# Scores of two heads side by side from three fp32r products, in a gated cross-attention and mixture-of-experts block

## What was changed

- Queries and keys are split into two fp32r parts (high and low) instead of three bf16 parts, and a score is three products (high·high, high·low, low·high): a contraction of 3 x 16 = 48 rows, 50 with the shift. Two heads stand on partitions 0 to 49 and 64 to 113 of the same stack, and their matmuls are issued one behind the other, each to a PSUM bank of its own.
- Pass A fills pairs of banks (one bank per head); one `reduce_max` covers both banks. The step's maxima are combined and transposed once, not per head; the shift goes through a bank of pass B and a DMA into the rows under the queries.
- Pass B's matmuls come as pairs of heads on a ring of 3 banks.
- The loop over steps is unrolled, and instructions come from one list of slots for all engines. A step's pass A runs ahead at an even rate across step bounds, 10 pairs ahead of the step.
- The product with the values is issued in two halves of 256 queries, with pass A and pass B in between; values are read in place, without the copy of a group.
- In the prologue three of four layer-norm chunks move from VectorE to GpSimd, weights are loaded from ScalarE's queue, and the splits are shorter.

```diff
-SPLIT = 6 * D
+HALF = 64
+SPLIT = 3 * D
 ROWS = SPLIT + 2
-Q_PARTS = [0, 0, 0, 1, 1, 2]
-K_PARTS = [0, 1, 2, 0, 1, 0]
+Q_PARTS = [0, 0, 1]
+K_PARTS = [0, 1, 0]
-FILLS = QT * HG * KC + HG
+FILLS = 2 * QT * KC
+LEAD = 10
+def slots():
...
+        row.append(("b", m, 0))
...
+        ahead(0)
...
+        if m:
+            row.append(("p", m - 1))
+        ahead(1)
+        row.append(("b", m, 1))
+        ahead(2)
+        if m:
+            row.append(("q", m - 1))
...
+        ahead(3)
...
-                nc.vector.reduce_max(piece_max[:, u, j:j + 1], ps_a[:, f % 4, 0:KPW[j]],
+                at_ = 2 * (pr % 2)
+                nc.vector.reduce_max(piece_max[:, s % 2, :, QT * w + t, j], ps_a[:, at_:at_ + 2, 0:KPW[j]],
                                      axis=AX.X).then_inc(a_reduced, 1)
...
-                    mm(ps_a[:, f % 4, 0:KPW[j]], queries(s, h, t * P, P, 0, SPLIT), keys(s, h, KP0[j], KPW[j], SPLIT),
-                       start=True, stop=True).then_inc(a_filled, 1)
+            def fill_a(pr):
+                s, w, t, j = pair_of(pr)
...
+                wait(pe, a_reduced, pr - 1)
+                for half in range(2):
+                    rows = slice(HALF * half, HALF * half + SPLIT)
+                    last = mm(ps_a[:, 2 * (pr % 2) + half, 0:KPW[j]], q_stack[rows, s % NC, w, t * P:(t + 1) * P],
+                              k_stack[rows, s // NC % 2, w, KP0[j]:KP0[j] + KPW[j]], start=True, stop=True)
+                last.then_inc(a_filled, 1)
...
+            def fill_b(m, w):
...
+                for half in range(2):
+                    h = 2 * half + w
+                    r = RING_AT["b", m, h]
+                    rows = slice(HALF * half, HALF * half + ROWS)
+                    wait(pe, b_emptied, r - BANKS + 1)
+                    mm(ps_b[0:KW[k], r % BANKS, :], k_stack[rows, s // NC % 2, w, k * P:k * P + KW[k]],
+                       q_stack[rows, s % NC, w, :], start=True, stop=True).then_inc(b_filled, 1)
...
+            def probs_times_v(m, n):
...
+                cols = slice(n * QC // 2, (n + 1) * QC // 2)
+                if n == 0:
+                    pe.wait_ge(b_emptied, RING_AT["b", m, HG - 1] + 1)
...
                 for h in range(HG):
-                    last = mm(ps_o[VW * h:VW * (h + 1), :], v_use[par][0:KW[k], k, h, :],
-                              probs[0:KW[k], (k + par) % 2, h, :], start=(k == 0), stop=(k == KT - 1))
-                last.then_inc(pv_done, 1)
+                    last = mm(ps_o[VW * h:VW * (h + 1), cols], v_all[0:KW[k], s // NC, k, h, :],
+                              probs[0:KW[k], m % 2, h, cols], start=(k == n == 0), stop=(k == KT - 1),
+                              skip_group_check=True)
+                if n:
+                    last.then_inc(pv_done, 1)
```

More of the change, by code:

```diff
@@ L48 @@
 KC = 4
-KP0 = [401 * j - max(0, j - 1) for j in range(KC)]
-KPW = [401] + [400] * (KC - 1)
-SPLIT = 6 * D
+KP0 = [0, 401, 801, 1201]
+KPW = [402, 400, 400, 400]
+KJ0 = [0, 402, 801, 1201]
+KJW = [402, 399, 400, 400]
+HALF = 64
+SPLIT = 3 * D
 ROWS = SPLIT + 2
+Q_PARTS = [0, 0, 1]
+K_PARTS = [0, 1, 0]
 VW = 32
@@ L81 @@
[L81 to L104, removed]
@@ L107, in projection_order @@
[L107 to L131, removed]
@@ L154, with ahead @@
                (12, 13), (None, None), (14, None), (None, None)]
+def slots():
+    out, done, shifts, full = [], FILLS + LEAD, 1, 0
+    for m in range(STEPS * KT):
+        s, k = m // KT, m % KT
+        row = []
+        def ahead(quarter):
+            nonlocal done
+            want = min(STEPS * FILLS, FILLS + LEAD + (4 * m + quarter + 1) * FILLS // (4 * KT))
+            while done < want:
+                row.append(("a", done))
+                done += 1
+        row.append(("b", m, 0))
+        if s == STEPS - 1 and LAST_PLACES[k][0] is not None:
+            row.append(("m", LAST_PLACES[k][0]))
+        ahead(0)
+        full += done == STEPS * FILLS
+        if shifts < STEPS and (done >= FILLS * (shifts + 1) + 4 or full == 3):
+            row.append(("s", shifts))
+            shifts += 1
+        if m:
[5 more added lines that the diff above has]
+            row.append(("q", m - 1))
+        if k == 0 and s:
+            row.append(("out", s - 1))
+        ahead(3)
+        if s == STEPS - 1 and LAST_PLACES[k][1] is not None:
+            row.append(("m", LAST_PLACES[k][1]))
+        out.append(row)
+    assert done == STEPS * FILLS and shifts == STEPS
+    return out
@@ new lines, with prologue_order @@
+LATER = ([(kind, 2 + a) for kind in "xq" for a in range(2)] + [("v", k) for k in range(KT)]
+         + [(kind, 2 * c + a) for c in range(2, NC) for kind in "xq" for a in range(2)]
+         + [("k", KC + j) for j in range(KC)])
+COST = {"v": 2, "x": 1, "q": 4, "k": 3}
+FIRST = [("k", 0), ("x", 0), ("x", 1), ("k", 1), ("q", 0), ("q", 1), ("k", 2), ("k", 3)]
+def prologue_order():
+    out = [("stats", 0), ("norm", 0)]
+    for what in FIRST:
+        out.append(("p", what))
+        if what[0] != "x":
+            out.append(("lo", what))
+    for c in range(1, NC):
+        out += [("stats", c), ("norm", c)]
+    later, spent, total = list(LATER), 0, sum(COST[kind] for kind, _ in LATER)
+    for f in range(FILLS + LEAD):
+        out.append(("a", f))
+        while later and spent * (FILLS - 2) <= (f + 1) * total:
+            what = later.pop(0)
+            spent += COST[what[0]]
+            out.append(("p", what))
+            if what[0] in "kq":
+                out.append(("lo", what))
+        if f == FILLS + 3:
+            out.append(("s", 0))
+    assert not later
+    return out
@@ new lines, in ring_order @@
+def ring_order(rows):
+    out = [("s", 0)]
+    for row in rows:
+        for token in row:
+            if token[0] == "s":
+                out.append(token)
+            elif token[0] == "b":
+                out += [("b", token[1], 2 * half + token[2]) for half in range(2)]
+    return out
+ORDER = prologue_order()
+SLOTS = slots()
+P_FILLS = [token[1] for token in ORDER if token[0] == "p"]
+PRO_AT = {what: n for n, what in enumerate(P_FILLS)}
+LATE_AT = {what: n for n, what in enumerate(token[1] for token in ORDER if token[0] == "lo" and token[1] not in FIRST)}
@@ L156 @@
+FULLS = 3
+RING_AT = {item: r for r, item in enumerate(ring_order(SLOTS))}
+BANKS = 3
 W_SPLITS = ["gu0", "dw0", "gu1", "dw1", "sg", "su", "sd"]
@@ L323, in flamingo_block, with pair_of, emptied @@
         d_filled, combined, stored = sem("d_filled"), sem("combined"), [sem(f"stored{t}") for t in range(QT)]
[L326 to L349, removed]
-            kind, n = what
-            return {"k": k_copied, "x": xnT_copied, "q": q_copied, "v": v_filled_out}[kind], n + 1
+        def pair_of(pr):
+            return pr // FILLS, pr % FILLS // (QT * KC), pr // KC % QT, pr % KC
+        def emptied(what):
+            kind, n = what
+            if kind == "x":
+                return xnT_copied, n + 1
+            if kind == "v":
+                return v_filled_out, n + 1
+            if what in FIRST:
+                return (k_low if kind == "k" else q_low), n + 1
+            return (k_high if kind == "k" else q_high), n + 1
         def parts_of(what):
@@ L383, in _ @@
[L383 to L388 removed]
+            for j in range(KC):
+                sp.dma_start(ctx_in[:, :, KJ0[j]:KJ0[j] + KJW[j]],
+                             ctxT[:, :, KJ0[j]:KJ0[j] + KJW[j]]).then_inc(ctx_loaded[j], 16)
@@ L427, in _ @@
+            stage_q(sp, 0)
+            sp.wait_ge(key_ones[0][0], 1)
+            stage_k(sp, 0, halves=(0,))
             sp.dma_start(wo_s[:, :, :], wo).then_inc(wo_loaded, 16)
@@ L508, in rstd1_of, with norm1 @@
                 pool.wait_ge(ln1_rstd, c + 1)
+            def norm1(c):
+                for t in range(QT * c, QT * (c + 1)):
+                    nc.gpsimd.tensor_scalar(x_in[:, t, :], x_in[:, t, :], mv1[:, t, 0:1], rstd1[:, t:t + 1],
+                                            ALU.subtract, ALU.mult).then_inc(ln1_done[c], 1)
+            ones_of(0, 1)
             rstd1_of(0)
+            pool.wait_ge(ln1_done[0], QT)
             blocks = v_mem[:, :].rearrange("p (a w) -> p a w", w=VW)
@@ L550, in _, with shift_of @@
-            for kind, what in ORDER:
+            def shift_of(s):
+                pool.wait_ge(step_max, s + 1)
+                wait(pool, b_emptied, RING_AT["s", s - 2] + 1 if s > 1 else 0)
+                hi, lo = (shift[:, s % 2, :, :, i, :].rearrange("p t h w -> p h w t") for i in range(2))
+                nc.gpsimd.tensor_copy(hi, neg_max[:, :, :, :]).then_inc(shift_high, 1)
+                pool.wait_ge(shift_high, s + 1)
+                nc.gpsimd.tensor_tensor(lo, neg_max[:, :, :, :], hi, ALU.subtract).then_inc(shift_low, 1)
@@ L551, in _ @@
+            for token in ORDER:
+                kind, what = token
                 if kind == "stats" and what:
                     rstd1_of(what)
-                elif kind == "max":
-                    shift_of(0, what)
```

(171 more changed lines are left out.)

410 lines of the change are left out of this document (140 added, 270 removed).

## What the kernel has to compute

```python
def reference(x, ctx, g_xattn, g_ffn, ...):
    xn = layernorm(x)
    q, k, v = heads(xn @ Wq.T + bq), heads(ctx @ Wk.T + bk), heads(ctx @ Wv.T + bv)
    attn = softmax(q @ k.T * 16 ** -0.5)               # per head: 2048 x 1601
    x = x + tanh(g_xattn) * (merge(attn @ v) @ Wo.T + bo)
    xn = layernorm(x)
    shared = silu(xn @ Sg.T) * (xn @ Su.T) @ Sd.T
    probs = softmax(xn @ router.T)                     # 8 experts
    cw = weights of the top two, renormalised
    experts = sum over e of cw[e] * (silu(gate_e(xn)) * up_e(xn)) @ down_e.T
    return x + tanh(g_ffn) * (experts + sigmoid(xn @ w.T) * shared)
```

## The kernel as it stood

| what | before |
| --- | --- |
| time, median of 3 executions | 976.23 us (973.2 to 978.04) |
| profiled execution: span from the first to the last instruction | 972.3 us, mean granted clock 0.986 |
| TensorE (PE) busy in the span | 921.5 us, 95% |
| VectorE (DVE) busy | 736.3 us, 76% |
| ScalarE (ACT) busy | 591.0 us, 61% |
| PE share of the chain that ended last | 84% |
| window 160 to 660 us (500 us): PE, DVE, ACT busy | 497.0, 416.3, 379.7 us |

### Its profile

The page is one execution under the profiler, slowest core; times in us unless marked ns, Lnnn a source line. Parts: engine busy times, 40 slices in busy tenths (PEclk is TensorE's granted clock), DMA queues, the critical chain, the costliest instruction groups (busy, mean ns, idle before and its releaser), DMA issues.

```text
span 972.3 us, 19994 instructions
## 1 busy us (share of the span) xinstructions
PE 921.5 (95%) x5332; PEld 445.8 (46%) x5332; DVE 736.3 (76%) x1561; ACT 591.0 (61%) x1113; POOL 179.7 (18%) x266
## 2 busy tenths in 40 slices
PE   5678999999999999999999999999879999999998
PEld 3433333333333333333333333333336888888887
DVE  5788878878879887797887887988754657666564
ACT  2236777777777777777777777777654242332422
POOL 6635100000000000000000000000652232332232
PEclk9789999999999999999999999999989999999999
DMA  5626010110401101041011032020010020100000
GB/s 192 84 87 84 1 53 1 53 49 3 97 5 51 51 0 51 22 80 51 0 51 47 5 126 120 35 83 16 1 66 0 1 77 12 66 22 0 12 12 22
DMA packets 24643, 43.46 MB, mean 45 GB/s; under 512 B 3744, under 2 KB 17312, under 8 KB 24608
## 3 DMA queue, kind: packets, MB, share of 16 engines
q1 hardware_dynamic: 24608, 43.02, 15.7%
HBM read 11.88 MB, written 2.10 MB: 14 GB/s over the span
## 4 chain that ended last, share of the span: by engine, by line
PE 84%; DVE 8%; issue 3%; ACT 2%; POOL 1%; DMA 1%; DVEq 0%; SPq 0%; POOLq 0%; ACTq 0%
PE ps_b L1097 21%; PE ps_o L1080 20%; PE ps_a L1060 17%; PE ps_a L1197 12%; PE ps_b L1217 6%; PE ps_a L1065 2%; ACT probs L710 1%; DVE xn L873 1%; DVE x_in L786 1%; DVE piece_max L819 1%; PE ps_o L1039 1%; DVE dw_hi L850 1%; DMA q_stack<-q_part 1%; PE ps_b L1039 1%; PE ps_b L1011 1%
## 5 line engine op out<-in xcount | busy, mean ns | idle before, releaser
L819 DVE TENSOR_REDUCE piece_max<-ps_a 128x1 f32<-128x400 f32 (+1 forms) x1024 | 520.1, 567 | 107.2 <-PE ps_a L1060 101.8
L710 ACT ACTIVATE probs<-ps_b 128x512 f32<-128x512 f32 (+1 forms) x832 | 435.7, 602 | 141.5 <-PE ps_b L1097 138.8
L1097 PE MATMUL ps_b<-q_stack,k_stack 98*128 (+2 forms) x832 | 312.6, 385 | 3.8 <-ACT probs L710 1.6
L1060 PE MATMUL ps_a<-k_stack,q_stack 96*128 (+2 forms) x1024 | 292.1, 336 | 14.1 <-DMA q_stack<-q_part 8.5
L1080 PE MATMUL ps_o<-probs,v_group 128*32 128x512 f32 (+1 forms) x1664 | 222.5, 607 | 0.7 <-ACT probs L710 0.7
L1097 PEld LDWEIGHTS ps_b<-q_stack,k_stack 98*128 (+2 forms) x832 | 80.2, 98 | 272.0 <-issue 203.2
L1060 PEld LDWEIGHTS ps_a<-k_stack,q_stack 96*128 (+1 forms) x1024 | 99.7, 98 | 90.6 <-DVE piece_max L819 15.9
L531 POOL CAST shift_parts<-neg_max 128x4 bf16<-128x4 f32 x64 | 12.1, 188 | 562.8 <-DVE neg_max L824 562.5
L602 POOL TENSOR_TENSOR hidden_lo<-hidden,hidden_hi 128x512 fp32r<-128x512 f32 x48 | 61.9, 1289 | 171.1 <-ACT hidden_hi L738 171.1
L747 ACT ACTIVATE silu<-ps_a 128x512 f32<-128x512 f32 x48 | 28.7, 598 | 93.7 <-PE ps_a L1197 93.7
L921 DVE TENSOR_TENSOR hidden<-silu,ps_a 128x512 f32<-128x512 f32 x48 | 33.0, 687 | 61.8 <-ACT silu L747 60.6
(11 more groups left out here) (178 smaller groups left out, 874.0 us busy)
## 6 DMA issues: line engine op xcount, KB each, us to landing
v_group<-v_all SPq DMA_DIRECT2D x16, 832.0 KB, 4.1
q_stack<-q_part SPq DMA_DIRECT2D x96, 64.0 KB, 2.8
k_stack<-k_part SPq DMA_DIRECT2D x24, 200.1 KB, 6.5
outT<-attention_out SPq DMA_DIRECT2D x4, 1024.0 KB, 6.4
x_in<-in_x SPq DMA_DIRECT2D x4, 512.0 KB, 8.9
gu<-in_gu SPq DMA_DIRECT2D x2, 1024.0 KB, 7.7
x_again<-in_x SPq DMA_DIRECT2D x4, 512.0 KB, 3.8
result<-res SPq DMA_DIRECT2D x16, 128.0 KB, 1.7
```

Source lines behind the costliest of these rows:

```text
L710: nc.scalar.activation(probs[0:KW[k], (k + par) % 2, h, :], ps_b[0:KW[k], b_bank(i, par), :], ACT.Exp, scale=SCALE).then_inc(exp_done, 1)
L819: nc.vector.reduce_max(piece_max[:, u, j:j + 1], ps_a[:, f % 4, 0:KPW[j]], axis=AX.X).then_inc(a_reduced, 1)
L1060: mm(ps_a[:, f % 4, 0:KPW[j]], queries(s, h, t * P, P, 0, SPLIT), keys(s, h, KP0[j], KPW[j], SPLIT), start=True, stop=True).then_inc(a_fil ...
L1097: mm(ps_b[0:KW[k], b_bank(i, par), :], keys(s, h, k * P, KW[k]), queries(s, h, 0, QC), start=True, stop=True).then_inc(b_filled, 1)
```

## A guess before measuring

TensorE was taken to set the attention steps' pace. Steps of 33 us, 6.5 less over some fifteen, save about 97 us and the prologue perhaps 4, the expert part stays: 875 us, range 845 to 925.

## Measured

Change in run time: -7.9%.

| | before | after |
| --- | --- | --- |
| median time | 977.07 us (4 executions) | 899.83 us (4 executions, 894.79 to 905.27) |
| ratio, 95% interval | | 0.921 (0.917 to 0.925) |
| span of the profiled execution | 972.3 us | 903.5 us |
| mean granted clock in it | 0.986 | 0.945 |
| first output copied out | 134.1 us | 144.6 us |

The 68.8 us between the spans are 93.6 us won in the middle steps, less 10.5 lost ahead of the first output, 10.0 in the last step and 4.3 behind it.

A forecast was written before the change was run, and what follows sets the result against it.

The forecast's parts named there:

- TensorE sets the step: Attention steps: TensorE is busy nearly without a gap before, at 40.0 us a step; its work after sums to 29 us.
- The forecast's split of VectorE's 0.50 us: Maxima in attention steps: of 0.50 us for 400 columns about 0.42 is columns, so a pair takes 0.92, a step 29.5.
- The heads of a pair overlap: Score matmuls on separate row halves overlap: 26 pairs of pass B at 0.25 us, 32 of pass A at 0.22.
- A step of 33 us: Attention step after the change: 33 us expected, 6.5 less than before, over some fifteen steps.
- three engines that would not mesh: Attention step: TensorE, VectorE and ScalarE each need near 29 us, on three and two pairs of banks; 33 us expected.
- The value product in halves: Products with the values in an attention step: 14.5 us in halves, with more weight loads, against 13.0 before.
- The prologue gains perhaps 4: Ahead of the attention steps: shorter splits, but about 39 us of paired maxima, gain perhaps 4 us.
- every step gains alike: Attention: 6.5 us less a step over some fifteen steps, about 97 us in all.
- fifteen equal intervals of 40.0 us: Output copies before the change, from 134.1 to 734.7 us, read as fifteen steps of 40.0 us each.
- The other way that was named: Attention: paired matmuls run one after the other, a step takes about 40.5 us, the kernel 990; chance of slower 0.11.

## Looking back

### Why the prediction was right in the middle and missed the ends

The change took the kernel from 977.07 to 899.83 us, and the forecast was 875, within 845 to 925. The main cause of the gain is that the two heads of a pair run side by side on TensorE, which sets the length of an attention step before and after: a step fell from 39.5 to 32.8 us. With the two matmuls of every pair forced one behind the other (each over the rows of both heads), at full clock, a step took 43.9 us and the kernel 1050.56 us, longer than before the change.

- **TensorE sets the step: held.** With the maxima over half of the columns, which took VectorE from 91 to 55% busy, the middle step stayed at 32.86 us. The forecast's split of VectorE's 0.50 us, 0.42 of it for 400 columns, stood in no row; the runs bear it out: a reduction of 400 columns in all took 0.57 us in the mean with the half maxima and one of 800 took 0.99 in the kernel after, 0.42 more. No run made ScalarE's work lighter; the trace shows TensorE waiting for it for 4.9 of 440 us.
- **The heads of a pair overlap: held, but a term was left out.** A pair of pass B was put at 0.25 us and one of pass A at 0.22, wherever it stands. Between pairs of the other pass they cost 0.23 and 0.18 (the latter with the value product issued whole), and a pair of pass B in turn cost 0.47 there (about 0.24 a matmul of 512 fp32r columns, as forecast, against 0.22 in bf16 before), so the overlap halves it. Next to a half value product a pair cost 0.34 and 0.28, about 0.1 us more, and nearly every half has a pair on either side. The forecast had nothing for that. What in the change from one kind of work to the other costs it was not tried; pairs in turn paid it too (0.56 instead of 0.47). In these runs the overlap made a pair of pass B 2.0 times as fast between pairs of pass A (0.47 to 0.23 us) and about 1.6 times next to the value product (0.56 to 0.34).
- **A step of 33 us: right, by two errors that cancelled.** The forecast summed TensorE to 29 us and added 4 for three engines that would not mesh. In fact TensorE alone needs nearly all of it: 32 pairs of pass A at 0.28, 26 of pass B, about 20 of them at 0.34 and 6 at 0.23, and 26 halves at 0.57 are 32.0 us; and in the middle the other two engines hardly hold it up. The 4 us were luck: they were meant for waits, and stood in for the pairs' price next to the value product.
- **The value product in halves counted only as a cost: incomplete.** Two halves took TensorE 1.14 us and one whole product 1.00, about as forecast (14.5 us a step for the halves; 14.8 measured); that the added weight loads make the difference was not tried. But with the product issued whole a step was 37.7 us at full clock, since ScalarE then stood idle 0.6 to 0.9 us in each slot. Without the halves most of the gain of a step is gone.
- **"The prologue gains perhaps 4", and every step gains alike: failed.** The first output came at 144.6 us, 10.5 later than before, and the last step grew from 48.3 to 58.3 us. At both places TensorE, now faster, waits for VectorE: from 84 us on for maxima with no projection left to do, and in the last step 3 us behind a split of the experts' weights and 6 us for the layer norm. There the granted clock falls from 1.00 to 0.50, and the work that follows, which TensorE bounds, takes about 1.7 times as long (a slot, a thirteenth of a step, 4.3 us in the first step, from 100 to 130 us, against 2.5 in the middle). With otherwise useless matmuls in the wait ahead of the first step the first output came at 132.8 us; with more of them in the last step that step took 50.0, and the kernel took 884.33 us: 15.5 of the 25 us between forecast and result came back with the clock. The rest was mis-sized even so: 132.8 us is 1.3 earlier than before and not 4, and 50.0 is no gain on 48.3. The forecast's fifteen equal intervals of 40.0 us were fourteen of 39.5 and a last one of 48.3; it priced the last one like the others.

The other way that was named, pairs in turn and 990 us, did not come about; the run that forced it at full clock, over the rows of both heads, took 1050.56, and the one on the rows of one head, whose clock stayed at 0.50, took 1574.97. Open are 4.3 us more behind the last output (237.6 to 241.9 us), which no run moved (242.1 with the useless matmuls at both ends).

### What to carry to other kernels

Two contractions of 48 to 50 rows shared TensorE here, one on each half of the rows, and that halved what a pair costs between other pairs (0.47 to 0.23 us). Most of the gain of a step hung on cutting the long value product in two, so that the other engines' banks were refilled in time (32.8 us a step against 37.7). Price a matmul by the neighbours that it will have: next to the value product a pair cost 0.1 us more than among pairs. When TensorE gets faster, look at the stretches where it now waits for another engine: the waits here were short (0.4 to 6 us), but behind them the granted clock was 0.50, at the front for some 43 us. Price the first and the last step by themselves, not as two more of the middle ones.

### What the runs showed of the hardware

- A clock that had fallen stayed down while TensorE's records showed it busy without a gap: with pairs in turn on the rows of one head the clock was 0.50 from 96 to 1275 us, with TensorE busy 600.00 of 600 us in the stretch shown. With the same pairs over the rows of both heads it also fell (0.70 from 84 to 95 us) but was back at 1.00 from 105 us on and in the middle steps, and in the kernel with pairs side by side it rose again at about 131 us. Why the first did not rise was not tried.
- Two fp32r matmuls of 512 columns one behind the other took 0.47 us between two pairs of pass A and 0.56 next to the value product; side by side, on the two halves of the rows, 0.23 and 0.34.
- The clock fell once without a wait: in the last step of the run with useless matmuls at both ends it went from 1.00 to 0.50 at about 633 us (1.00 from 632 to 633, 0.85 to 634, then 0.50), behind the router's sixteen matmuls of 20 columns.
